# Unit 12's pair table moves from TensorE and ScalarE to GpSimd

## The chip, the cores and the metric

The kernel runs on the 8 cores of one Trainium2 chip. Each core takes one sequence of 256 tokens (two tiles of 128, t = 0 and t = 1) and all of the weights, and nothing is exchanged between cores. The metric is the device time of the slowest core in microseconds. Before the change three runs gave 79.42, 79.50 and 79.64 us, a median of 79.5 us.

The engines are named as the profile names them: PE is TensorE's matmul and PEld its weight load, DVE is VectorE, ACT is ScalarE, POOL is GpSimd, SP is SyncE.

## The reference, cut to what matters

Two attention layers and a quantised feed-forward come first; they end about 36 us into the span and the change does not touch them. What it touches is the last layer, a product-key memory with 8 heads, 32 keys per half and 1024 = 32 x 32 experts:

```python
q = (x_norm @ wq).reshape(B, T, HEADS, 2, DIM_KEY)
sim = jnp.einsum('bthpd,hkpd->pbthk', q, keys)
s1, i1 = jax.lax.top_k(sim[0], K)
s2, i2 = jax.lax.top_k(sim[1], K)
all_scores = (s1[..., :, None] + s2[..., None, :])   # K*K pair sums
final_scores, pk = jax.lax.top_k(all_scores, K)      # the best 16 of a head
hidden = gelu(x_norm . expert_down[final_idx]) * relu(final_scores)
out = sum over heads and picks of hidden * expert_up[final_idx]
```

The kernel gathers nothing. For each token and head it forms the sums of all 32 x 32 pairs, finds the threshold that the 16th best sum has, sets every sum below it to zero, adds the 8 heads up, multiplies by the gelu of all 1024 experts and projects with one matrix product.

## The kernel before, in words

A **unit** is one head of one tile: units 0 to 7 are tile 0, 8 to 15 tile 1. Its table `weight[:, u, :]` has 128 tokens x 1024 pairs. Every unit passes through four steps, on engines that are synchronised by semaphores alone; each engine works through its own list, in the order in which the code is written.

1. *Pairs*, the table of sums. A PE unit is made by four matmuls of 512 columns into one of three buffers of PSUM, two banks each (`work`, `ring[0]`, `ring[1]`; the table `slots` says which, lines 683 and 686), and ScalarE copies it to `weight` (`read_pairs`, at line 797). A unit of `POOL_UNITS` is made by GpSimd instead, by one addition of two broadcast rows of scores straight into `weight` (line 378). There is no PSUM in that way.
2. *Threshold*. VectorE finds it per tile (`tails`, `first_round`, `without_first`, `second_round`, `near`, `threshold`); GpSimd helps with `candidates` and `tail_candidates` (lines 357 to 371). The second round waits for GpSimd's `tail_candidates`.
3. *Selection*, sums below the threshold to zero. VectorE does it for 13 units in one operation (`select`, line 1381). Its two table inputs are the buffer in PSUM and `weight`, or `weight` twice (for a GpSimd unit, and for units 12 and 13). Units 0, 1 and 8 (`MASKED`) go another way: ScalarE makes a mask of zeros and ones (`above_of` line 997, `sign_of` line 1003) and GpSimd multiplies by it (`masked`, line 394).
4. *Sum over heads*. TensorE transposes and accumulates, eight 128 x 128 products to a unit (`sum_head`, line 699). Tile 0's sum is finished by units 0 and 1; tile 1 has the order 14, 10, 11, 15, 8, 12, and then 13 and 9 in halves.

After tile 0's sum VectorE multiplies by `hidden` (`weigh`, line 1390), TensorE projects (`project_out`, line 713) and VectorE writes the result (`finish`, line 1397); tile 1 ends the kernel in the same way. The gelu of the experts (`hidden_units`, line 728 on TensorE) is put between the units.

A buffer of PSUM can be written again when its reader is done. TensorE's list therefore has waits such as `selected, chosen(6)` ahead of `pairs(12)`, and `pairs_read` of units 12 and 13 ahead of `pairs(14)` and `pairs(15)`.

Of the kernel before, what the change touches and what calls it, by code (L numbers as in the profile page):

```python
# [28 lines left out]

POOL_UNITS = (0, 1, 8, 9, 10, 11)
MASKED = (0, 1, 8)


# [9 lines left out]
def flamingo_core(nc, x, ctx_1024, g_xattn, g_ffn, WK, WV, WQ, w_gate, w_up, w_down,  # L45
# [32 lines left out]

    pe_units = [u for u in range(UNITS) if u not in POOL_UNITS]
    halved = {u for u, _ in LAST_HALVES}  # L80
# [6 lines left out]
    with ExitStack() as stack:  # L87
# [3 lines left out]
        def sem(name):  # L91
# [3 lines left out]
        ring = [stack.enter_context(nc.psum_tensor(f"ring{i}", [P, NE], F32)) for i in range(2)]  # L95
# [9 lines left out]
        turned_xn = ring[1][:, 512:512 + SEQ]  # L105
        turned_split = [flat_summed.bitcast(BF16), ring[0][:].bitcast(BF16)]
        slots = {u: (work[:], ring[1][:], ring[0][:])[i % 3] for i, u in enumerate(range(2, 8))}
        slots.update({12: ring[1][:], 13: ring[0][:], 14: ring[1][:], 15: ring[0][:]})
        unit_banks = [flat_summed[:, 0:512], flat_summed[:, 512:1024], bank[0], bank[1]]
        projected = [summed[:, 0, :], ring[0][:, 0:P]]  # L110
        sums = [summed, work.rearrange("p (c t) -> p c t", t=P)]
# [149 lines left out]
        second_done, top_half_ready, slack_ready, near_ready, theta_ready, pairs_mm, pairs_read, pool_pairs, selected = map(sem, (  # L261
            "second_done", "top_half_ready", "slack_ready", "near_ready", "theta_ready", "pairs_mm", "pairs_read", "pool_pairs",
            "selected"))
# [41 lines left out]
        def _(pool):  # L305
# [62 lines left out]
            def tail_candidates(t):  # L368
                tv = top8[:, t].rearrange("p (h q) r -> p h q r", q=2)
                pool.wait_ge(tail_ready, 2 * t + 2)  # L370
                tt(cand[:, t, :, NF:NC], tail2[:, t], tv[:, :, 0, 0:1].broadcast_to([P, HEADS, NK]),
                   ALU.add).then_inc(tail_added, 1)

            def pairs(u):

                t, h = divmod(u, HEADS)
                half = sim[:, t, h * PK:(h + 1) * PK].rearrange("p (q k) -> p q k", q=2)
                tt(weight[:, u, :].rearrange("p (i j) -> p i j", j=NK),  # L378
                   half[:, 0, :].unsqueeze(2).broadcast_to([P, NK, NK]),
                   half[:, 1, :].unsqueeze(1).broadcast_to([P, NK, NK]), ALU.add).then_inc(pool_pairs, 1)  # L380
# [9 lines left out]
            def masked(u):  # L390

                n = MASKED.index(u)
                pool.wait_ge(mask_ready, n + 1)
                tt(weight[:, u, :], weight[:, u, :], mask[:, n % 2, :], ALU.mult).then_inc(pool_selected, 1)  # L394
# [11 lines left out]
            pairs(9)  # L406
            pairs(10)
            pairs(11)
            tail_candidates(1)
            masked(0)  # L410
            masked(1)
# [3 lines left out]
        def _(pe):  # L415
# [260 lines left out]
            def pairs(u):  # L676

                t, h = divmod(u, HEADS)
                i = h - SPLIT_FROM[t]
                s = slots[u]  # L680
                pe.wait_ge(splitT_ready, t + 1)
                for k in range(NE // 512):
                    mm(s[:, k * 512:(k + 1) * 512], splitT[:, t, i, :], pick_hm[:, k * 512:(k + 1) * 512],  # L683
                       start=True, stop=False)
                for k in range(NE // 512):
                    last = mm(s[:, k * 512:(k + 1) * 512], splitT[:, t, SPLIT[t] + i // 2, :],  # L686
                              pick_lo[:, h % 2, k * 512:(k + 1) * 512], start=False, stop=True)
                last.then_inc(pairs_mm, 1)
# [15 lines left out]
            def sum_head(u):  # L704
                sum_part(u, 0, range(EC))
# [16 lines left out]
            def hidden_units(n):  # L722

                if n == 0:
                    pe.wait_ge(xnT_ready, 1)
                for k in range(2):
                    c = 2 * n + k
                    last = mm(unit_banks[n][:, k * SEQ:(k + 1) * SEQ], downT[:, c * P:(c + 1) * P], xnT[:],  # L728
                              start=True, stop=True)
                last.then_inc(hidden_mm, 1)  # L730
# [34 lines left out]
            pairs(7)  # L765
            sum_head(3)
            pe.wait_ge(selected, chosen(6))
            pairs(12)
            sum_head(4)
            pe.wait_ge(selected, chosen(7))  # L770
            pairs(13)
            sum_head(5)
            pe.wait_ge(pairs_read, pe_units.index(12) + 1)
            pairs(14)
            hidden_units(2)
            hidden_units(3)
            sum_head(6)
# [18 lines left out]
        def _(act):  # L796
# [177 lines left out]
            def read_pairs(u):  # L974

                act.wait_ge(pairs_mm, pe_units.index(u) + 1)
                cp(weight[:, u, :], slots[u]).then_inc(pairs_read, 1)
# [11 lines left out]
            def above_of(u):  # L989

                n = MASKED.index(u)
                t, h = divmod(u, HEADS)
                act.wait_ge(pool_pairs, POOL_UNITS.index(u) + 1)
                act.wait_ge(minus_theta_ready, t + 1)
                if n >= 2:
                    act.wait_ge(pool_selected, n - 1)
                nc.scalar.activation(mask[:, n % 2, :], weight[:, u, :], ACT.Relu,  # L997
                                     bias=minus_theta[:, t, h:h + 1]).then_inc(mask_above, 1)

            def sign_of(u):  # L1000
                n = MASKED.index(u)
                act.wait_ge(mask_above, n + 1)
                nc.scalar.activation(mask[:, n % 2, :], mask[:, n % 2, :], ACT.Sign).then_inc(mask_ready, 1)  # L1003
# [24 lines left out]
            read_pairs(7)  # L1028
            above_of(0)
            sign_of(0)  # L1030
            read_pairs(12)
            above_of(1)
            sign_of(1)
            read_pairs(13)
# [9 lines left out]
        def _(dve):  # L1044
# [325 lines left out]
            def select(u, part=0):  # L1370

                t, h = divmod(u, HEADS)
                w = weight[:, u, :]
                if u in pe_units:
                    dve.wait_ge(pairs_read, pe_units.index(u) + 1)
                else:
                    dve.wait_ge(pool_pairs, POOL_UNITS.index(u) + 1)
                dve.wait_ge(theta_ready, t + 1)
                source = slots[u] if u in pe_units and u not in (12, 13) else w
                cols = slice(part * NE // 2, (part + 1) * NE // 2) if u in halved else slice(0, NE)  # L1380
                stt(w[:, cols], source[:, cols], theta[:, t, h:h + 1], w[:, cols], ALU.is_ge,  # L1381
                    ALU.mult).then_inc(selected, 1)
# [32 lines left out]
            near(0)  # L1415
            threshold(0)
            select(2)
            best_halves(1, 0)
            best_halves(1, 1)
            best_half(1)  # L1420
            for u in range(3, 8):
                select(u)
# [8 lines left out]
            near(1)  # L1431
            threshold(1)
            select(14)
            select(10)
            select(11)
# [18 lines left out]
def build_program(shapes):  # L1454
    nc = bass.Bass("TRN2", target_bir_lowering=False)
    args = [nc.dram_tensor(f"in_{name}", shape, mybir.dt.from_np(dtype), kind="ExternalInput").ap()
            for name, shape, dtype in shapes]
    out = nc.dram_tensor("out", shapes[0][1], F32, kind="ExternalOutput").ap()
    flamingo_core(nc, *args, out)
    return nc  # L1460
# [14 lines left out]
```

## Time and profile before

| | us |
|---|---|
| runs | 79.42, 79.50, 79.64; median 79.5 |
| the profiled execution | 79.61 |
| its span (first to last instruction) | 78.1, on core 1; cores 77.5 to 78.1 |
| PE busy | 68.6 (88%) |
| DVE busy | 59.5 (76%) |
| ACT busy | 46.7 (60%) |
| POOL busy | 32.0 (41%) |
| mean granted TensorE clock | 0.998 to 1.000 of full speed on the 8 cores |

The profiled execution is 1.5 us longer than its span, which counts from the first to the last instruction. Rows below have the start in microseconds from the start of the span, then the duration, the engine, the line, the operation, what is written and read, and the number of instructions that were merged. Consecutive matmuls overlap: four of 512 columns are followed by the next product 0.86 us after they began, although the two rows show 0.59 us each. The time of a step on TensorE is therefore read from start to start.

### The profile page before, as it was taken

What the parts mean: (1) busy time and instruction counts of PE and PEld (TensorE: products, weight loads), DVE (VectorE), ACT (ScalarE), POOL (GpSimd) and SP (SyncE); (2) the same over time, 40 slices, a digit from 0 to 9 for tenths busy, and PEclk for the clock granted to TensorE, in tenths of its full rate; (3) what the DMA queues carried; (4) which work ended last, traced back from release to release, by engine and by line L of the source; (5) the groups of instructions that cost most, each with busy time, mean ns of one, the idle gap of its engine ahead of it and who ended that gap; (6) DMA issues with size and microseconds to landing.
All of it is one profiled execution on the core that took longest, in us unless ns stands there. A gap on an engine that the chain in (4) does not pass through costs nothing.

```text
span 78.1 us, 1970 instructions; the slowest of 8 cores (77.5 to 78.1 us)
## 1 busy us (share of the span) xinstructions
PE 68.6 (88%) x540; PEld 55.7 (71%) x540; DVE 59.5 (76%) x278; ACT 46.7 (60%) x85; POOL 32.0 (41%) x45
## 2 busy tenths in 40 slices
PE   1999899899997998988693988999999999999970
PEld 1999688696695885566572553566678989999960
DVE  1463558888988887573899979996999899979640
ACT  0705447699478825547579898985999988000000
POOL 4535400042000012200098999999859915700000
PEclk9999999999999999999999999999999999999999
DMA  0756999993000000000000000000000000001001
GB/s 0 210 161 178 241 185 208 344 321 109 5 4 0 0 8 0 0 4 0 0 0 0 0 0 13 4 0 0 0 0 0 0 8 0 0 0 38 0 8 34
DMA packets 5409, 4.06 MB, mean 52 GB/s; under 512 B 277, under 2 KB 5014, under 8 KB 5398
## 3 DMA queue, kind: packets, MB, share of 16 engines
q1 hardware_dynamic: 5110, 3.80, 18.1%
q10 hardware_dynamic: 288, 0.13, 0.7%
q8 instruction: 5, 0.08, 0.4%
q14 instruction: 6, 0.05, 0.3%
HBM read 3.80 MB, written 0.13 MB: 50 GB/s over the span
## 4 chain that ended last, share of the span: by engine, by line
PE 62%; DVE 12%; issue 11%; ACT 5%; POOL 4%; DVEq 1%; ACTq 0%; POOLq 0%
PE summed L699 9%; PE work L699 9%; PE summed L421 7%; PE ring L683 5%; PE ring L686 4%; PE ring L713 2%; PE summed L713 2%; PE work L728 2%; DVE top L1317 2%; DVE hh L1233 2%; PE ring L639 1%; PE work L466 1%; POOL cand L362 1%; PE summed L498 1%; PE work L686 1%
## 5 line engine op out<-in xcount | busy, mean ns | idle before, releaser
L378 POOL TENSOR_TENSOR weight<-sim 128x1024 f32<-128x1024 f32 x6 | 11.3, 1907 | 0.0
L797 ACT ACTIVATE weight<-ring 128x1024 f32<-128x1024 f32 x8 | 8.0, 1017 | 1.4 <-PE ring L686 1.2
L1381 DVE SCALAR_TENSOR_TENSOR weight<-ring,theta,weight 128x1024 f32<-128x1024 f32 x6 | 7.6, 1281 | 1.0 <-ACT weight L797 0.9
L699 PEld LDWEIGHTS summed<-ident,weight 128*128 128x128 f32 x64 | 7.3, 141 | 1.4 <-issue 0.5
L394 POOL TENSOR_TENSOR weight<-weight,mask 128x1024 f32<-128x1024 f32 x3 | 7.2, 2408 | 2.6 <-ACT mask L1003 2.6
L699 PE MATMUL summed<-ident,weight 128*128 128x128 f32 x64 | 8.0, 273 | 0.0
L421 PE MATMUL summed<-warm_in 128*128 128x128 bf16 x51 | 5.9, 294 | 1.6 <-DVE warm_in L1050 1.6
L699 PE MATMUL work<-ident,weight 128*128 128x128 f32 x64 | 7.3, 273 | 0.0
L699 PEld LDWEIGHTS work<-ident,weight 128*128 128x128 f32 x64 | 7.1, 141 | 0.0
L421 PEld LDWEIGHTS summed<-warm_in 128*128 128x128 bf16 x51 | 5.2, 137 | 1.9 <-issue 1.6
L1381 DVE SCALAR_TENSOR_TENSOR weight<-weight,theta 128x512 f32<-128x512 f32 (+1 forms) x7 | 6.5, 974 | 0.0
L329 POOL TENSOR_TENSOR rstd<-var_eps,mhalf 128x1 f32<-128x1 f32 x2 | 1.2, 603 | 12.8 <-DVE var_eps L1098 12.8
L801 ACT ACT_TABLE_LOAD x4 | 5.1, 1283 | 2.1 <-DVE warm_in L1050 2.1
L683 PE MATMUL ring<-pick_hm,splitT 128*128 128x512 bf16 x16 | 4.7, 378 | 0.4 <-ACT splitT L797 0.3
L686 PE MATMUL ring<-pick_lo,splitT 128*128 128x512 bf16 x16 | 4.8, 378 | 0.0
L1317 DVE MAX8 top<-sim 128x8 f32<-128x32 f32 x32 | 3.3, 179 | 1.3 <-ACT sim L797 1.3
L508 PEld LDWEIGHTS work<-keysT,wqT 128*128 128x128 f32 x32 | 4.0, 192 | 0.1
L357 POOL TENSOR_TENSOR cand<-sim,top 128x256 f32<-128x256 f32 x2 | 1.3, 626 | 6.9 <-DVE top L1317 6.9
L508 PE MATMUL work<-keysT,wqT 128*128 128x32 f32 x32 | 4.0, 265 | 0.0
L386 POOL TENSOR_TENSOR floor<-floor_sq,half 128x2 f32<-128x2 f32 x1 | 0.7, 705 | 7.9 <-DVE var_eps L1085 7.9
L1133 DVE TENSOR_REDUCE w_abs<-ffn_in 128x1 f32<-128x512 f32 x3 | 2.0, 683 | 2.0 <-DMA ffn_in<-in_L_ffn_w_gate 1.2
L997 ACT ACTIVATE mask<-weight,minus_theta 128x1024 f32<-128x1024 f32 x3 | 3.4, 1145 | 0.1
(235 smaller groups left out, 175.8 us busy)
## 6 DMA issues: line engine op xcount, KB each, us to landing
wq_in<-in_L_ffn_wq SPq DMA_DIRECT2D x2, 512.0 KB, 9.0
down_in<-in_L_ffn_expert_down SPq DMA_DIRECT2D x1, 512.0 KB, 11.3
up<-in_L_ffn_expert_up SPq DMA_DIRECT2D x1, 512.0 KB, 11.7
ffn_in<-in_L_ffn_w_gate SPq DMA_DIRECT2D x1, 256.0 KB, 5.1
ffn_in<-in_L_ffn_w_up SPq DMA_DIRECT2D x1, 256.0 KB, 6.2
ffn_in<-in_L_ffn_w_down SPq DMA_DIRECT2D x1, 256.0 KB, 5.2
keys_in<-in_L_ffn_keys SPq DMA_DIRECT2D x1, 256.0 KB, 6.3
xin<-in_x SPq DMA_DIRECT2D x1, 128.0 KB, 2.7
```

The lines of the kernel that those rows point to most:

```text
L378: tt(weight[:, u, :].rearrange("p (i j) -> p i j", j=NK), half[:, 0, :].unsqueeze(2).broadcast_to([P, NK, NK]), half[:, 1, :].unsqueeze(1) ...
L394: tt(weight[:, u, :], weight[:, u, :], mask[:, n % 2, :], ALU.mult).then_inc(pool_selected, 1)
L421: mm(to, warm_in[:], warm_in[:], start=True, stop=True, skip_group_check=True)
L508: last = mm(bank[0][:, c * NK:(c + 1) * NK], wqT[:, c, :], keysT[:, h // 4, q, k0:k0 + NK], start=True, stop=True)
L683: mm(s[:, k * 512:(k + 1) * 512], splitT[:, t, i, :], pick_hm[:, k * 512:(k + 1) * 512], start=True, stop=False)
L686: last = mm(s[:, k * 512:(k + 1) * 512], splitT[:, t, SPLIT[t] + i // 2, :], pick_lo[:, h % 2, k * 512:(k + 1) * 512], start=False, stop=True)
L699: last = mm(sums[t][:, c, :], weight[:, u, c * P:(c + 1) * P], ident[:], start=(at == 0 and c % 4 == 0), stop=(at == HEADS - 1 and c % 4 = ...
L797: cp = lambda o, i: nc.scalar.activation(o, i, ACT.Copy)
L801: nc.scalar.activation(table_probe[:], minus_round[:], function)
L997: nc.scalar.activation(mask[:, n % 2, :], weight[:, u, :], ACT.Relu, bias=minus_theta[:, t, h:h + 1]).then_inc(mask_above, 1)
L1317: i = nc.vector.max(top8[:, t, 2 * h + q, :], s4[:, h, q, :])
L1381: stt(w[:, cols], source[:, cols], theta[:, t, h:h + 1], w[:, cols], ALU.is_ge, ALU.mult).then_inc(selected, 1)
```

## The change

Unit 12 joins the units that GpSimd makes, as the last of them, behind unit 11. `pairs(12)` and its wait leave TensorE's list and `read_pairs(12)` leaves ScalarE's. The buffers are dealt out anew: unit 13 gets `ring[1]`, unit 14 `ring[0]`, unit 15 `ring[1]`. The pairs of 13 and 14 stand on TensorE where those of 12 and 13 stood, and the wait for the reading of unit 12 is gone. VectorE's `select(12)` still reads `weight` twice, and waits for GpSimd where it waited for ScalarE.

```diff
-POOL_UNITS = (0, 1, 8, 9, 10, 11)
+POOL_UNITS = (0, 1, 8, 9, 10, 11, 12)
...
-        slots.update({12: ring[1][:], 13: ring[0][:], 14: ring[1][:], 15: ring[0][:]})
+        slots.update({13: ring[1][:], 14: ring[0][:], 15: ring[1][:]})
...
             pairs(11)
+            pairs(12)
             tail_candidates(1)
...
             pe.wait_ge(selected, chosen(6))
-            pairs(12)
+            pairs(13)
             sum_head(4)
             pe.wait_ge(selected, chosen(7))
-            pairs(13)
+            pairs(14)
             sum_head(5)
-            pe.wait_ge(pairs_read, pe_units.index(12) + 1)
-            pairs(14)
             hidden_units(2)
...
             sign_of(0)
-            read_pairs(12)
             above_of(1)
...
-                source = slots[u] if u in pe_units and u not in (12, 13) else w
+                source = slots[u] if u in pe_units and u != 13 else w
```

On TensorE, from the pairs of unit 12 to those of unit 15, the list before reads as follows (a pair of rows at lines 683 and 686 is one unit's pairs, a row at line 699 the sum of one or two units of eight products each, line 728 the experts):

```order
L683 MATMUL ring1<-pick_hm,splitT 128x512 x2
L686 MATMUL ring1<-pick_lo,splitT 128x512 x2
L699 MATMUL summed<-ident,weight 128x128 x8
L683 MATMUL ring0<-pick_hm,splitT 128x512 x2
L686 MATMUL ring0<-pick_lo,splitT 128x512 x2
L699 MATMUL summed<-ident,weight 128x128 x8
L683 MATMUL ring1<-pick_hm,splitT 128x512 x2
L686 MATMUL ring1<-pick_lo,splitT 128x512 x2
L728 MATMUL work<-xnT,downT 128x256 x4
L699 MATMUL summed<-ident,weight 128x128 x16
L683 MATMUL ring0<-pick_hm,splitT 128x512 x2
L686 MATMUL ring0<-pick_lo,splitT 128x512 x2
```

The same stretch of the changed list, whose lines are one higher:

```order
L684 MATMUL ring1<-pick_hm,splitT 128x512 x2
L687 MATMUL ring1<-pick_lo,splitT 128x512 x2
L700 MATMUL summed<-ident,weight 128x128 x8
L684 MATMUL ring0<-pick_hm,splitT 128x512 x2
L687 MATMUL ring0<-pick_lo,splitT 128x512 x2
L700 MATMUL summed<-ident,weight 128x128 x8
L729 MATMUL work<-xnT,downT 128x256 x4
L700 MATMUL summed<-ident,weight 128x128 x16
L684 MATMUL ring1<-pick_hm,splitT 128x512 x2
L687 MATMUL ring1<-pick_lo,splitT 128x512 x2
```

The first two pairs stand where they stood and now carry units 13 and 14. The third pair, between the sum of unit 5 and the experts, is gone, and the last one (unit 15) writes `ring[1]`.

On GpSimd, from the candidates of tile 1 to the end, the list before is:

```order
L357 TENSOR_TENSOR cand<-sim,top 128x8x32 [waits sim_ready,top8_found]
L362 TENSOR_TENSOR cand<-top 128x8x7 x2
L362 TENSOR_TENSOR cand<-top 128x8x8 x2
L349 TENSOR_TENSOR gate_rstd<-rstd,gates 128x2 [waits gates_ready]
L378 TENSOR_TENSOR weight<-sim 128x1024 x3
L371 TENSOR_TENSOR cand<-tail,top 128x8x32 [waits tail_ready]
L394 TENSOR_TENSOR weight<-weight,mask 128x1024 [waits mask_ready] x3
```

The changed list:

```order
L357 TENSOR_TENSOR cand<-sim,top 128x8x32 [waits sim_ready,top8_found]
L362 TENSOR_TENSOR cand<-top 128x8x7 x2
L362 TENSOR_TENSOR cand<-top 128x8x8 x2
L349 TENSOR_TENSOR gate_rstd<-rstd,gates 128x2 [waits gates_ready]
L378 TENSOR_TENSOR weight<-sim 128x1024 x4
L371 TENSOR_TENSOR cand<-tail,top 128x8x32 [waits tail_ready]
L394 TENSOR_TENSOR weight<-weight,mask 128x1024 [waits mask_ready] x3
```

A fourth pair table (line 378) stands ahead of `tail_candidates(1)` (line 371) and of the masking of units 0, 1 and 8 (line 394).

## Rows read from the trace of the kernel before

**Rows 1.** The page: busy time of each engine, and TensorE's granted clock by slices.

```profile
PE 68.6 (88%) x540; PEld 55.7 (71%) x540; DVE 59.5 (76%) x278; ACT 46.7 (60%) x85; POOL 32.0 (41%) x45
PEclk9999999999999999999999999999999999999999
```

**Rows 2.** The chain that ended last: its last idle time before 75 us.

```profile
56.15 0.08 issue
```

**Rows 3.** TensorE in order of time, from unit 13's pairs to the last sums.

```profile
56.23 0.59 PE L683 MATMUL ring<-pick_hm,splitT 128*128 128x512 bf16 x2
...
57.96 0.59 PE L683 MATMUL ring<-pick_hm,splitT 128*128 128x512 bf16 x2
...
58.82 1.89 PE L728 MATMUL work<-xnT,downT 128*128 128x256 f32 x8
...
62.30 0.59 PE L683 MATMUL ring<-pick_hm,splitT 128*128 128x512 bf16 x2
...
63.16 1.91 PE L699 MATMUL summed<-ident,weight 128*128 128x128 f32 x16
64.91 2.78 PE L699 MATMUL work<-ident,weight 128*128 128x128 f32 x24
67.53 1.95 PE L713 MATMUL summed<-up,gw 128*128 128x128 f32 x16
69.31 4.53 PE L699 MATMUL work<-ident,weight 128*128 128x128 f32 x40
```

**Rows 4.** GpSimd in order of time, from unit 10's pairs to its last instruction.

```profile
52.52 1.90 POOL L378 TENSOR_TENSOR weight<-sim 128x1024 f32<-128x1024 f32 x1
54.39 1.91 POOL L378 TENSOR_TENSOR weight<-sim 128x1024 f32<-128x1024 f32 x1
57.43 0.64 POOL L371 TENSOR_TENSOR cand<-tail,top 128x256 f32<-128x256 f32 x1 [1.14 <-DVE tail L1326]
58.02 4.71 POOL L394 TENSOR_TENSOR weight<-weight,mask 128x1024 f32<-128x1024 f32 x2
65.29 2.47 POOL L394 TENSOR_TENSOR weight<-weight,mask 128x1024 f32<-128x1024 f32 x1 [2.56 <-ACT mask L1003]
```

**Rows 5.** ScalarE in order of time, from unit 12's copy to unit 8's mask.

```profile
56.61 1.01 ACT L797 ACTIVATE weight<-ring 128x1024 f32<-128x1024 f32 x1
...
59.71 1.92 ACT L797 ACTIVATE weight<-ring 128x1024 f32<-128x1024 f32 x2
...
62.47 0.23 ACT L986 ACTIVATE minus_theta<-theta 128x8 f32<-128x8 f32 x1
...
64.09 1.06 ACT L1003 ACTIVATE mask<-mask 128x1024 f32<-128x1024 f32 x1
```

**Rows 6.** VectorE in order of time, from tile 1's second round to tile 0's result.

```profile
59.81 0.26 DVE L1356 MAX8 second<-cand 128x8 f32<-128x94 f32 x1
...
61.58 0.17 DVE L1368 TENSOR_REDUCE theta<-near 128x8 f32<-128x16 f32 x1
...
63.05 1.28 DVE L1381 SCALAR_TENSOR_TENSOR weight<-weight,theta 128x1024 f32<-128x1024 f32 x1
...
64.24 1.28 DVE L1381 SCALAR_TENSOR_TENSOR weight<-weight,theta 128x1024 f32<-128x1024 f32 x1
...
65.44 1.22 DVE L1390 TENSOR_TENSOR gw<-summed,hidden 128x1024 f32<-128x1024 f32 x1
...
69.58 0.35 DVE L1397 SCALAR_TENSOR_TENSOR y<-summed,gate_rstd,xs 128x128 f32<-128x128 f32 x1 [0.54 <-PE summed L713]
```

**Rows 7.** In order of time: GpSimd's normalisation, and the TensorE turn that waits for it.

```profile
42.11 0.61 POOL L344 TENSOR_TENSOR xhat<-xhat,rstd 128x256 f32<-128x256 f32 x1
...
42.87 0.41 PE L719 MATMUL ring<-ident,xhat 128*128 128x128 f32 x2 [1.27 <-POOL xhat L344]
```

**Rows 8.** Groups by line on VectorE: 38.9 to 42 us, then 56.31 to 57.4 us.

```profile
L1326 DVE MATCH_REPLACE8 tail<-top,sim 128x32 f32<-128x32 f32 x8 | 1.3, 176 | 0.0
...
L1326 DVE MATCH_REPLACE8 tail<-top,sim 128x32 f32<-128x32 f32 x6 | 1.0, 176 | 0.0
```

## The prediction

> **What bounds the kernel now.** I read the page first. TensorE is the busiest engine, at 88% of the span, and its granted clock shows a 9, 90% of full speed or more, in all 40 slices [rows 1]. Then the chain of waits: from 44 us on it runs along TensorE alone, and the last moment before 75 us in which TensorE does nothing is the 0.08 us at 56.15 [rows 2]. Then TensorE in order of time [rows 3]: from 56.23 each step begins where the one before left off, up to the sums that begin at 69.31. So behind 56.23 a microsecond of TensorE's work is a microsecond of the kernel, until another engine comes late. Last I read the three engines that hand something to TensorE in that stretch, for how late each may come: GpSimd [rows 4], ScalarE [rows 5], VectorE [rows 6].
>
> **What leaves TensorE.** Four matmuls of 512 columns. Unit 14's pairs begin at 57.96 and the experts behind them at 58.82 [rows 3], so a unit's pairs cost 0.86 us. Units 13 and 14 take the places of 12 and 13; the second of these keeps its start at 56.23, because it waits for the selection of unit 7, which the change leaves alone. What vanishes is the third place, at 57.96. The experts, the sums of 6 and 7, the pairs of 15 and the sum of unit 0 all move 0.86 us forward. The sums of 0 and 1 begin at 63.16 and the next sum at 64.91, 0.875 us each, so TensorE came to unit 1 at 64.04, and comes there at 63.18.
>
> **What leaves ScalarE.** The copy at 56.61; the two like it at 59.71 take 1.92 us for two [rows 5], so about 0.9 us from start to start. ScalarE is later than nobody here. Units 13 and 14 are copied from 58.81 and 59.71 on, and unit 15's pairs, which wait for 13's copy, come up at 61.44. This edit is worth nothing by itself.
>
> **What GpSimd gains.** One table of pairs. Two starts in a row are 52.52 and 54.39 [rows 4], 1.87 us apart. Unit 11 begins at 54.39, so unit 12 begins at 56.26, and the next instruction at 58.13 instead of 57.43. GpSimd had idled 1.14 us there, waiting for VectorE's tails, so 1.14 us of the 1.87 are hidden and 0.70 (58.13 less 57.43) are passed on:
>
> - `tail_candidates(1)` ends at 58.13 + 0.64 = 58.77. VectorE's second round, which needs it, begins at 59.81 [rows 6]. The cover is 1.04 us and the threshold at 61.58 stays where it is. Were the cover gone, every later selection would be late by the excess.
> - The masking of 0 and 1 began at 58.02 and took 4.71 for both. It begins at 58.72 and ends at 63.43 instead of 62.73. Its masks are ready early enough: ScalarE is 0.9 us ahead.
> - Unit 8's masking waits for ScalarE's mask, not for GpSimd, and TensorE takes unit 8 behind unit 15, at about 69.8, against an end at 67.76 before. Nothing to pay there.
>
> **The new wait.** TensorE comes to unit 1 at 63.18, and GpSimd is done at 63.43. To this the handover is added: GpSimd's normalisation ended at 42.72 and the turn that waited for it began at 42.87, 0.15 us [rows 7]; the longest near it is 0.27 us, from the end of the projection (69.31) to the result that waited for it (69.58) [rows 3, 6]. So unit 1's sum begins between 63.58 and 63.70, and TensorE waits 0.40 to 0.52 us. Queued behind this wait are all the sums of tile 1. Of the 0.86 us, 0.34 to 0.46 are left.
>
> **Does that rest reach the end?** Unit 1's sum at 63.64 in place of 64.04, then three sums of 0.87 to 67.13, which was 67.53. Their inputs are there: the selections of 10 and 11 end at 64.33 and 65.52 [rows 6], while the sums come up at 65.39 and 66.26. The projection needs VectorE's product, which begins at 65.44 and takes 1.22, so 66.66. It begins at 67.13, the result of tile 0 at 69.18; before, VectorE had waited 0.54 us for it [rows 6] and now waits 0.14. The four half selections behind it move by the same 0.40, and so do the last sums, the last products and the output. Sum: 0.86 less 0.46 is 0.40 us.
>
> **VectorE beside GpSimd.** The tails of tile 1 now run beside a table of pairs. Tile 0's ran beside GpSimd's candidates, at 176 ns each, and tile 1's six of 56.31 and later beside nothing, at 176 too [rows 8]. So nothing is charged. The other new neighbours are unit 1's masking, until 63.43, and the selection of unit 10, which begins at 63.05 and reads `weight` twice. Before, the masking was over at 62.73. One row has such a pair: unit 8's masking began at 65.29, while the selection of unit 11 (64.24 to 65.52) was running, and took 2.47 us where the two before took 4.71 / 2 = 2.36 [rows 4, 6]. GpSimd lost about 0.1 us in an overlap of 0.15 to the next start on VectorE at 65.44. There VectorE was first; here GpSimd is. The bounds: VectorE waits the 0.38 us, which costs nothing, since the selection of 11 would end at 65.9 and the product at 67.04, still ahead of the projection; or GpSimd waits, which is the third rival. I take the first end, because in the row the engine that was running was not held up (1.28 us for 11 as for 10).
>
> The Trainium skill has a rule on this: "SBUF — State Buffer", section "Who interferes with whom", says that a VectorE instruction with two SBUF inputs and a GpSimd instruction that reads SBUF share a port, that whichever starts first holds it for the whole instruction, and that the other is blocked. The row at 65.29 agrees, for the case that VectorE is first; by the rule GpSimd, first at 63.05, would not be delayed and the sum stays at 0.40.
>
> **The forecast.** 79.61 - 0.40 = 79.21 us for an execution like the profiled one. That one is 0.11 above the median of the runs, so 79.1 us against 79.5.
>
> **The rivals.**
>
> 1. *The port's loss is spread, or the handover is longer.* If the overlap costs GpSimd as in the row, 0.1 lost in 0.15 to 0.23 us, its last 0.38 us are stretched by 0.2 to 0.3. The gain is 0.1 to 0.2: 79.3 to 79.4. For it: the only row of this pair shows a loss on GpSimd's side. Against it: there VectorE had the port already.
> 2. *GpSimd's delay does not bind.* If unit 1's masking were finished by 63.0, the whole 0.86 would come through until VectorE's product binds: 78.65. The durations of line 394 speak against it.
> 3. *Slower: the selections of 10 and 11 take the port from unit 1's masking.* Place: 63.05. GpSimd has 0.38 us left and resumes at 64.24 or, as the two selections follow each other without a gap, at 65.44. Unit 1's sum then begins at 64.8 or 66.0, against 64.04 before: 0.75 or 1.9 us later, 80.25 or 81.4. It decides once the masking is stretched by more than 0.40. For it: VectorE's instruction was not slowed in the one row. Against it: GpSimd is in the middle of its instruction.
> 4. *Slower: unit 8's masking gets in front of the selection of 11.* ScalarE's chain for unit 8 hangs on the threshold (end 61.75); its first step began at 62.47 behind other work [rows 5, 6] and can begin at 61.85, so the masking comes at 65.29 - 0.62 = 64.67. The selection of 11 begins at 64.24, or at 64.6 if that of 10 was held up by 0.38. If GpSimd is first, VectorE waits until about 67.0 and the end comes some 2 us later, 81.5. That is the same port rule of the Trainium skill ("SBUF — State Buffer", "Who interferes with whom") turned against the change. The order of starts, closer than 0.1 us in one case only, speaks against it.
>
> **How the numbers follow.** Forecast 0.60, rival 1 (and any other small loss) 0.20, rival 2 0.03, rival 3 0.13, rival 4 0.04. A difference of 0.3% is 0.24 us, about what a measurement of this kernel can tell from none. The forecast's 0.34 to 0.46 lies above that by 0.1 to 0.2 only, so I give 0.05 of it to "the same": faster 0.58, same 0.25, slower 0.17. The forecast's own range, with the 0.11 us by which the runs differ among themselves, is 78.9 to 79.3; rival 1 and no change reach to 79.75; the lower end takes in part of rival 2. 78.7 to 79.9 leaves out rivals 3 and 4.
>
> **What the profile after must show.** On TensorE: no third pair between the sum of unit 5 and the experts, which begin near 57.96 (counting from the same second pair at 56.23); an idle time of 0.3 to 0.5 us ahead of unit 1's sum, released by GpSimd. On GpSimd: four tables without a gap, no idle time ahead of `tail_candidates(1)`, masking of 0 and 1 of 4.7 us together, ending near 63.4. On VectorE: the second round without a wait, the wait ahead of tile 0's result down from 0.54 to about 0.1. I am wrong if unit 1's masking takes clearly over 2.4 us, if the second round waits for GpSimd, or if TensorE doesn't wait for unit 1 at all.

## The result, and the profile after

The changed kernel takes 79.36 us (median of 18 runs) against 79.65 us before (18 runs beside them): the ratio is 0.9957, 95% interval 0.9940 to 0.9973, so 0.34 us faster (0.22 to 0.48). Forecast were 79.1 us against a median of 79.5, 0.40 us. A second comparison of the same two kernels, with the experiments below, gave 0.9992 (0.9959 to 1.0025) and told nothing from no change: a run's time is that of its slowest core, and what the cores do before tile 1's threshold differs from core to core, by 0.6 to 0.8 us in most of those traces and by 1.9 us in one (the threshold ended between 61.0 and 63.0 us).

The traces are sharper than the times. From the end of tile 1's threshold to the end of the last result all eight cores of a profile agree within 0.05 us in every kernel here but one (experiment 3); this time, **the tail**, is used below. Before, with the threshold at 61.58 + 0.17 [rows 6] and the last result at 75.78:

```profile
75.78 0.35 DVE L1397 SCALAR_TENSOR_TENSOR y<-ring,gate_rstd,xs 128x128 f32<-128x128 f32 x1 [1.07 <-PE ring L713]
```

76.13 less 61.75 is 14.38 us. After, by VectorE in order of time:

```profile
61.55 0.17 DVE L1366 TENSOR_REDUCE theta<-near 128x8 f32<-128x16 f32 x1
61.82 1.28 DVE L1379 SCALAR_TENSOR_TENSOR weight<-ring,theta,weight 128x1024 f32<-128x1024 f32 x1
63.02 1.47 DVE L1379 SCALAR_TENSOR_TENSOR weight<-weight,theta 128x1024 f32<-128x1024 f32 x1
64.42 1.27 DVE L1379 SCALAR_TENSOR_TENSOR weight<-weight,theta 128x1024 f32<-128x1024 f32 x1
65.61 1.21 DVE L1388 TENSOR_TENSOR gw<-summed,hidden 128x1024 f32<-128x1024 f32 x1
...
69.14 0.35 DVE L1395 SCALAR_TENSOR_TENSOR y<-summed,gate_rstd,xs 128x128 f32<-128x128 f32 x1
...
75.33 0.35 DVE L1395 SCALAR_TENSOR_TENSOR y<-ring,gate_rstd,xs 128x128 f32<-128x128 f32 x1 [1.07 <-PE ring L714]
```

75.68 less 61.72 is 13.96 us on this core, 13.93 to 13.96 on the eight, where it was 14.38 to 14.39: about 0.44 us less. The selection of unit 10 (at 63.02) takes 1.47 us where it took 1.28 [rows 6].

TensorE after (all times of this trace are some 0.03 us earlier than before: the second pairs began at 56.23 and now begin at 56.20):

```profile
56.20 0.59 PE L684 MATMUL ring<-pick_hm,splitT 128*128 128x512 bf16 x2
...
57.93 1.89 PE L729 MATMUL work<-xnT,downT 128*128 128x256 f32 x8
...
61.41 0.59 PE L684 MATMUL ring<-pick_hm,splitT 128*128 128x512 bf16 x2
...
62.27 1.04 PE L700 MATMUL summed<-ident,weight 128*128 128x128 f32 x8
63.56 1.06 PE L700 MATMUL summed<-ident,weight 128*128 128x128 f32 x8 [0.25 <-POOL weight L394]
64.46 2.78 PE L700 MATMUL work<-ident,weight 128*128 128x128 f32 x24
67.08 1.95 PE L714 MATMUL summed<-up,gw 128*128 128x128 f32 x16
68.87 4.53 PE L700 MATMUL work<-ident,weight 128*128 128x128 f32 x40
```

The experts stand 1.73 us behind the second pairs, where they stood 2.59 behind them [rows 3]: the 0.86 us are gone. The threshold did not move against TensorE's list: it begins 5.35 us behind the second pairs in both traces (61.58 less 56.23 and 61.55 less 56.20), so the fourth table cost VectorE nothing before the tail begins. Ahead of unit 1's sum there is a wait that rows 3 does not have, released by GpSimd. Its true size is from start to start: unit 0's sum began at 62.27 and needs 0.87, so TensorE was there at 63.14 and began at 63.56, 0.42 us later. GpSimd after:

```profile
52.49 5.68 POOL L378 TENSOR_TENSOR weight<-sim 128x1024 f32<-128x1024 f32 x3
58.10 0.65 POOL L371 TENSOR_TENSOR cand<-tail,top 128x256 f32<-128x256 f32 x1
58.70 4.72 POOL L394 TENSOR_TENSOR weight<-weight,mask 128x1024 f32<-128x1024 f32 x2
64.61 3.31 POOL L394 TENSOR_TENSOR weight<-weight,mask 128x1024 f32<-128x1024 f32 x1 [1.20 <-ACT mask L1002]
```

The idle time of 1.14 us [rows 4] is filled, unit 1's masking ends at 63.42 instead of 62.73, and unit 8's takes 3.31 us instead of 2.47. The chain of waits, which ran along TensorE alone from 47.67 us on, now runs along GpSimd up to that masking and along TensorE from there:

```profile
61.03 2.40 POOL weight L394
63.42 0.14 issue
63.56 1.06 PE summed L700 x8
```

### The profile page after: what moved, and what is told of

The parts are those of the page before. It is cut to its first block, busy times and chain, and to the rows that moved or that the text cites. A ratio compares the mean times of both kernels' runs of the same rounds, so it can differ in the third digit from the quotient of the medians.

```text
span 77.6 us, 1955 instructions; the slowest of 8 cores (76.9 to 77.6 us)
## 1 busy us (share of the span) xinstructions
PE 67.4 (87%) x532; PEld 55.2 (71%) x536; DVE 59.6 (77%) x278; ACT 45.9 (59%) x84; POOL 34.8 (45%) x46
## 4 chain that ended last, share of the span: by engine, by line
PE 42%; POOL 26%; issue 13%; DVE 11%; ACT 3%; DVEq 1%; POOLq 0%; ACTq 0%
POOL weight L378 15%; PE work L700 9%; PE summed L422 7%; POOL weight L394 3%; POOL cand L362 3%; PE ring L714 2%; PE summed L714 2%; PE work L509 2%; DVE top L1315 2%; POOL cand L371 2%; PE ring L524 2%; PE ring L640 1%; PE summed L700 1%; PE work L422 1%; POOL cand L357 1%
## 5 line engine op out<-in xcount | busy, mean ns | idle before, releaser
L378 POOL TENSOR_TENSOR weight<-sim 128x1024 f32<-128x1024 f32 x7 | 13.2, 1917 | 0.0
L394 POOL TENSOR_TENSOR weight<-weight,mask 128x1024 f32<-128x1024 f32 x3 | 8.0, 2692 | 1.2 <-ACT mask L1002 1.2
L796 ACT ACTIVATE weight<-ring 128x1024 f32<-128x1024 f32 x7 | 7.0, 1020 | 1.4 <-PE ring L687 1.2
L684 PE MATMUL ring<-pick_hm,splitT 128*128 128x512 bf16 x13 | 3.9, 378 | 0.6 <-ACT splitT L796 0.3
L687 PE MATMUL ring<-pick_lo,splitT 128*128 128x512 bf16 x13 | 3.9, 378 | 0.1
L1002 ACT ACTIVATE mask<-mask 128x1024 f32<-128x1024 f32 x3 | 3.2, 1058 | 0.3
```

Source lines behind the costliest of these rows:

```text
L378: tt(weight[:, u, :].rearrange("p (i j) -> p i j", j=NK), half[:, 0, :].unsqueeze(2).broadcast_to([P, NK, NK]), half[:, 1, :].unsqueeze(1) ...
L796: cp = lambda o, i: nc.scalar.activation(o, i, ACT.Copy)
```

## The experiments

**Theory A**: 0.86 us leave TensorE, 0.42 of them are lost in the wait for unit 1's masking, and nothing else is lost. **Theory B**: the rest is held back somewhere else (by VectorE or behind it), or a table on GpSimd costs by itself. On the port between VectorE and GpSimd: the one that comes first holds it and the other waits, or (**theory C**) GpSimd is the one that yields.

### 1. No table for unit 12 at all

```diff
-POOL_UNITS = (0, 1, 8, 9, 10, 11, 12)
+POOL_UNITS = (12, 0, 1, 8, 9, 10, 11)
...
             pick_rows()
+            nc.gpsimd.memset(weight[:, 12, :], 1.0).then_inc(pool_pairs, 1)
...
-            pairs(12)
             tail_candidates(1)
```

> The changed kernel without the pairs of unit 12: its table is a constant that GpSimd writes near 9 us, so unit 12's part of the result is left out; TensorE, ScalarE and VectorE run the changed lists. Theory A (0.86 us leave TensorE, about 0.4 of it is lost in the wait for unit 1's masking, nothing else is lost): the masking of 0 and 1 ends 0.7 us earlier, near 62.7 us, TensorE does not wait ahead of unit 1, unit 10's selection is back at 1.28 us, and the kernel is 0.3 to 0.4 us faster than the changed one (from there VectorE's product for tile 0 binds), 0.7 to 0.8 against before, a ratio near 0.990. Theory B (the rest of the 0.86 us is held by VectorE or by work behind, GpSimd's delay has no part in it): as the changed kernel, ratio 0.9957.

Measured: 0.9939 of before (0.9906 to 0.9973), 79.16 us; the tail is 13.73 us on all eight cores, 0.22 less than the changed kernel's. TensorE's rows:

```profile
62.52 1.91 PE L700 MATMUL summed<-ident,weight 128*128 128x128 f32 x16
64.27 2.78 PE L700 MATMUL work<-ident,weight 128*128 128x128 f32 x24
67.02 2.02 PE L714 MATMUL summed<-up,gw 128*128 128x128 f32 x16
68.88 4.53 PE L700 MATMUL work<-ident,weight 128*128 128x128 f32 x40
```

VectorE's product for tile 0:

```profile
65.66 1.22 DVE L1388 TENSOR_TENSOR gw<-summed,hidden 128x1024 f32<-128x1024 f32 x1
```

The sums of 0 and 1 are one row again, without a wait, and unit 10's selection took 1.27 us. So GpSimd's delay is what the wait is made of, and theory B falls for it. But the 0.42 us do not all come back: the sums of tile 1 now end at 66.89 (three of 0.87 from 64.27), the projection waits for VectorE's product (until 66.88) and begins at 67.02, and from its start to the next sum it takes 1.86 us where it took 1.79. My 0.3 to 0.4 was too much by 0.1 to 0.2: behind VectorE's product 0.2 us are lost in all, where I had counted at most 0.1.

### 2. A table for nobody in the kernel before

```diff
+        unread = sb("unread", [P, NE])
...
             pairs(11)
+            extra = sim[:, 1, 4 * PK:5 * PK].rearrange("p (q k) -> p q k", q=2)
+            tt(unread[:].rearrange("p (i j) -> p i j", j=NK),
+               extra[:, 0, :].unsqueeze(2).broadcast_to([P, NK, NK]),
+               extra[:, 1, :].unsqueeze(1).broadcast_to([P, NK, NK]), ALU.add)
             tail_candidates(1)
```

> The kernel before, with one more pair table on GpSimd behind unit 11 that nobody reads or waits for; TensorE, ScalarE and VectorE have the lists of before. Theory A: TensorE comes to unit 1 at 64.04 us, 0.45 us behind the delayed masking (63.43 and 0.15 for the handover), so it waits for nothing and the time is that of before, within 0.1 us (ratio 0.999 to 1.001), although unit 10's selection takes 1.47 us as in the changed kernel. Theory B (one more table on GpSimd costs by itself, through VectorE or the port): 0.2 to 0.45 us slower, ratio 1.0025 to 1.006.

Its four runs, 79.33 to 88.0 us, decided nothing, so it ran again:

> The kernel before with one more table on GpSimd that nobody reads, timed again because four runs of it spread from 79.3 to 88.0 us. Theory A: the time of before, ratio 0.999 to 1.001, with 14.38 us from the end of tile 1's threshold to the end of the last result. Theory B (a table on GpSimd costs by itself): ratio 1.0025 to 1.006.

Measured: 1.0018 (0.9984 to 1.0052), which holds the time of before and also the lower part of theory B. The traces decide: the tail is 14.38 to 14.39 us on all eight cores in both profiles, that of before to 0.01 us. Nor does the table cost anything ahead of the tail: TensorE's experts begin 2.91 to 2.93 us before the end of the threshold on all cores, as before the change. GpSimd and VectorE in the first profile:

```profile
58.76 4.69 POOL L395 TENSOR_TENSOR weight<-weight,mask 128x1024 f32<-128x1024 f32 x2
...
63.09 1.44 DVE L1386 SCALAR_TENSOR_TENSOR weight<-weight,theta 128x1024 f32<-128x1024 f32 x1
```

The masking ends at 63.45 as in the changed kernel and unit 10's selection is held up as there (1.44 us), but TensorE comes to unit 1 only at 64.08 and waits for nothing. Both delays are free as long as TensorE has its 0.86 us of work: that work is the cover that the expectation named. So theory B falls for the table as well.

### 3. Unit 12's table behind the masking

```diff
-            pairs(12)
             tail_candidates(1)
             masked(0)
             masked(1)
+            pairs(12)
```

> The changed kernel with unit 12's pairs behind the masking of units 0 and 1 on GpSimd. Theory A with the port (whichever starts first holds it, and a VectorE instruction with two SBUF inputs waits for it): the masking ends near 62.7, the table runs from 62.7 to 64.6, unit 10's selection comes at 63.0 and takes 2.5 to 2.7 us instead of 1.47, every VectorE step behind it is 1.1 to 1.2 us late, and the projection of tile 0 begins near 68.0: 0.8 to 1.0 us slower than the changed kernel, 0.4 to 0.6 slower than before, ratio 1.005 to 1.008. Theory C (GpSimd is the one that yields, or both merely slow down a little): TensorE's wait ahead of unit 1 is gone and VectorE keeps its times: 0.3 us faster than the changed kernel, ratio near 0.991.

Measured: 1.0645 of before (1.0607 to 1.0683), 84.65 us. That is far more than the 0.4 to 0.6 us against before that the theory gave, and it is the run that taught most. On a core whose clock stayed at full speed the tail is 17.17 us, 2.79 more than before. VectorE and GpSimd on that core (3):

```profile
62.56 2.63 DVE L1379 SCALAR_TENSOR_TENSOR weight<-weight,theta 128x1024 f32<-128x1024 f32 x1
...
65.11 3.36 DVE L1379 SCALAR_TENSOR_TENSOR weight<-weight,theta 128x1024 f32<-128x1024 f32 x1
```

```profile
57.53 4.70 POOL L394 TENSOR_TENSOR weight<-weight,mask 128x1024 f32<-128x1024 f32 x2
62.20 1.90 POOL L378 TENSOR_TENSOR weight<-sim 128x1024 f32<-128x1024 f32 x1
64.15 3.25 POOL L394 TENSOR_TENSOR weight<-weight,mask 128x1024 f32<-128x1024 f32 x1
```

The table holds up unit 10's selection, 2.63 us as expected. Then unit 8's masking comes at 64.15, waits behind that selection, and is served as soon as it is done: unit 11's selection, which stands right behind unit 10's on VectorE, finds the port taken until the masking ends at 67.40 and lasts 3.36 us, 2.08 more than alone. That is the collision of the prediction's fourth rival, at the price it was given (some 2 us), in a kernel where I had not looked for it: the expectation ended with unit 10. Theory C falls: GpSimd's table kept its 1.90 us.

The rest up to 84.65 us is TensorE's clock. TensorE waited 0.74 and 2.2 us for the two selections, here on core 3:

```profile
65.33 1.06 PE L700 MATMUL work<-ident,weight 128*128 128x128 f32 x8 [0.74 <-DVE weight L1379]
68.62 1.06 PE L700 MATMUL work<-ident,weight 128*128 128x128 f32 x8 [2.22 <-DVE weight L1379]
```

Behind these waits four of the eight cores show a lower granted clock, here core 2 in stretches:

```profile
65.30:68.60 3.30, 1.06 (x8) 0.86 (x8) 3.30 (x2) 0.00 (x0) 2.15 (x1) 0.85 0.00 0
68.60:70.40 1.80, 1.73 (x8) 1.76 (x9) 1.80 (x2) 0.00 (x0) 0.00 (x0) 0.50 0.03 9
70.40:74.00 3.60, 3.60 (x18) 3.60 (x18) 1.65 (x2) 0.00 (x0) 0.00 (x0) 0.50 0.00 0
74.00:78.50 4.50, 4.50 (x42) 4.49 (x40) 3.61 (x7) 0.00 (x0) 0.00 (x0) 0.95 0.06 16
```

(The columns are the stretch, its length, the busy times of PE, PEld, DVE, ACT and POOL, the granted clock, and the DMA.) From 68.6 to 74.0 the clock is 0.50, the lower of its two levels, and that core's tail is 19.63 us. Core 3 waited as long and kept 1.00; why some cores keep the clock and others do not, these runs do not show. In the other four runs of this kernel five to eight cores have a mean granted clock of 0.98 or less, so the slowest core pays for it in every run.

### 4. The sum of unit 14 ahead of unit 1's

```diff
-            sum_head(1)
             pe.wait_ge(hidden_ready, EC // 2)
             sum_head(14)
+            sum_head(1)
...
-                dve.wait_ge(head_summed, HEADS if t == 0 else UNITS + 2 * (j // 2))
+                dve.wait_ge(head_summed, HEADS + 1 if t == 0 else UNITS + 2 * (j // 2))
```

> The changed kernel with the sum of unit 14 ahead of the sum of unit 1 on TensorE, nothing else. Theory A: the wait for unit 1's masking (0.4 us from start to start) is gone, a shorter one of about 0.2 us for the selection of unit 14 (ends at 63.1) takes its place, and the projection begins 0.15 to 0.2 us earlier, where the product on VectorE binds: 0.1 to 0.2 us faster than the changed kernel, 0.5 to 0.6 against before, ratio 0.992 to 0.994. Theory B (the wait ahead of unit 1 covers nothing that counts): as the changed kernel, ratio 0.9957.

Measured: 0.9959 (0.9927 to 0.9990); the tail is 13.89 to 13.94 us, mostly 13.90: 0.04 less than the changed kernel. The mechanism came as said, the size did not:

```profile
62.22 1.04 PE L700 MATMUL summed<-ident,weight 128*128 128x128 f32 x8
63.20 1.07 PE L700 MATMUL work<-ident,weight 128*128 128x128 f32 x8
64.10 1.04 PE L700 MATMUL summed<-ident,weight 128*128 128x128 f32 x8
64.97 1.91 PE L700 MATMUL work<-ident,weight 128*128 128x128 f32 x16
66.89 2.02 PE L714 MATMUL summed<-up,gw 128*128 128x128 f32 x16
68.75 4.53 PE L700 MATMUL work<-ident,weight 128*128 128x128 f32 x40
```

The wait ahead of unit 1 is gone, the one for unit 14 is 0.1 us, and the projection, which waits for VectorE's product (65.53 + 1.21 = 66.74), begins 0.13 us earlier than in the changed kernel (5.23 us behind the end of the threshold instead of 5.36). But it takes 1.86 us to the next sum in place of 1.79, as in experiment 1: behind a wait the projection costs TensorE some 0.07 us more than behind TensorE's own work. 0.13 less 0.07 is 0.06, which is what the tail lost on these two cores (13.96 to 13.90). The product is late because unit 10's selection is still held up, so the next two attack that.

### 5 and 6. Unit 1's masking earlier, alone and with experiment 4

```diff
             candidates(1)
-            gate_scale()
             pairs(9)
...
             masked(1)
+            gate_scale()
             masked(8)
```

> The changed kernel with GpSimd's small product of gate and rstd (0.19 us, 0.15 from start to start, at 50.5 us) moved behind the masking of unit 1, into GpSimd's idle time there. In the traces so far, the time from the end of tile 1's threshold to the end of the last result is the same on all cores within 0.03 us: 14.38 before, 13.94 changed. Theory A (GpSimd's end of unit 1's masking is what TensorE waits for, and its overlap with unit 10's selection what VectorE waits for): the masking ends 0.15 us earlier, TensorE's wait shrinks by 0.15, unit 10's selection from 1.47 to about 1.33 us, and that time becomes 13.79 to 13.80: 0.15 us faster than the changed kernel, 0.6 against before, ratio near 0.9925. Theory B (the wait at unit 1 hides another that ends at the same time): 13.90 or more.

> Both: the product of gate and rstd behind unit 1's masking on GpSimd, and the sum of unit 14 ahead of that of unit 1 on TensorE. With the sum of unit 14 first alone, the time from the end of tile 1's threshold to the end of the last result was 13.90, since VectorE's product for tile 0 then comes last; that product stands behind unit 10's selection, which the masking holds up by 0.17 to 0.19 us. Theory A: the hold falls to about 0.04, and the time becomes 13.73 to 13.77, near the 13.73 of the kernel whose table for unit 12 was a constant: 0.2 us faster than the changed kernel, 0.6 to 0.65 against before, ratio near 0.992. Theory B (the hold of the selection does not carry to the end): 13.88 to 13.90, as with the sum of unit 14 first alone.

Measured: alone 0.9934 of before (0.9907 to 0.9961), 79.19 us, tail 13.79 to 13.81; with experiment 4, 0.9937 (0.9904 to 0.9970), 79.09 us, tail 13.77 to 13.81. Alone it gives what theory A said: the masking ends 0.15 us earlier against the threshold, the selection is held up by 0.05 only, and the tail is 0.14 shorter. GpSimd, VectorE and TensorE in experiment 5 (threshold's end at 61.66):

```profile
58.47 4.71 POOL L394 TENSOR_TENSOR weight<-weight,mask 128x1024 f32<-128x1024 f32 x2
```

```profile
62.96 1.33 DVE L1379 SCALAR_TENSOR_TENSOR weight<-weight,theta 128x1024 f32<-128x1024 f32 x1
```

```profile
66.85 1.95 PE L714 MATMUL summed<-up,gw 128*128 128x128 f32 x16
68.64 4.53 PE L700 MATMUL work<-ident,weight 128*128 128x128 f32 x40
```

TensorE in experiment 6 (threshold's end at 61.65):

```profile
66.75 2.02 PE L714 MATMUL summed<-up,gw 128*128 128x128 f32 x16
68.61 4.53 PE L700 MATMUL work<-ident,weight 128*128 128x128 f32 x40
```

The two together give nothing more: the projection begins 0.09 us earlier than in experiment 5, but behind a wait, and takes 1.86 us to the next sum where it took 1.79. The expectation of 13.73 to 13.77 was missed by up to 0.04 us: experiment 1's 13.73 already holds the longer projection, and the hold of the selection was 0.04 to 0.07 us rather than 0.04. What the moved product of 2 columns met is a row of its own:

```profile
63.13 1.22 POOL L349 TENSOR_TENSOR gate_rstd<-rstd,gates 128x2 f32<-128x2 f32 x1
```

It took 0.19 us at its old place. Here unit 10's selection (62.96, 1.33 us) had the port, and GpSimd waited for it, in time that it has.

### 7. The changed kernel beside them

> The changed kernel once more, beside the others on the same chip: ratio 0.9945 to 0.9965, 13.93 to 13.96 us from the end of tile 1's threshold to the end of the last result.

Measured: 0.9992 (0.9959 to 1.0025), tail 13.93 to 13.96. The ratio missed what I expected, the tail did not. By the spans of all cores in all runs of this comparison, the median core took 77.7 us before (33 runs), 77.2 here (12), 77.1 in experiment 5 (12) and 77.8 in experiment 2's second timing (12). So experiments 5 and 6, whose tails agree, are the fastest kernels here that compute everything, 0.14 us ahead of the changed one by the tail; by the times alone this is not shown for experiment 5 or 6, since their intervals overlap that of the changed kernel.

## Why the prediction was right

- *The chain before* was read too far back: the prediction has it on TensorE alone from 44 us on, but it passes through ScalarE until 47.43. From 47.67 on it is TensorE's, which is all that the sum uses:

```profile
46.61 0.82 ACT splitT L797
47.43 0.24 issue
47.67 0.59 PE ring L683 x2
```

- *What TensorE gives up* was 0.86 us, and is 2.59 less 1.73, 0.86.
- *What GpSimd passes on*: forecast a start of `tail_candidates(1)` at 58.13 and an end of the masking at 63.43; seen at 58.10 and 63.42 in a trace that is 0.03 earlier. Taking the starts from row to row, rather than the durations, made this exact. VectorE's second round began at 59.79 without a wait, and the cover of 1.04 us held.
- *The new wait*: forecast 0.40 to 0.52 us with a handover of 0.15 to 0.27; seen 0.42 with a handover of 0.14. The lower end, that of the row in which the same two engines meet [rows 7], was the nearer one.
- *The rest to the end*: forecast 0.34 to 0.46, taken 0.40; seen 0.44 in the tail and 0.34 (0.22 to 0.48) in the times. Experiments 1 and 2 show the two halves apart: without GpSimd's delay the tail is 13.73, and with GpSimd's delay alone it is 14.38. The 79.36 us themselves lie a little above the forecast's own 78.9 to 79.3, because the kernel before took 79.65 us beside it and not 79.5; it is the difference that was forecast.
- *VectorE's wait ahead of tile 0's result* was to fall from 0.54 to 0.14. It fell to nothing: unit 10's selection was held up by 0.19 us, so VectorE comes last there itself. It cost nothing in this kernel, as the first bound said, and about 0.1 us in experiment 4 (13.90 against the 13.79 of experiment 6).
- *The port*: VectorE waits for GpSimd, the end that I took. The size was half of the 0.38 us that I gave as its bound, 0.19. The sentence of the prediction that the gain could be 0.1 to 0.2 because the loss is spread (rival 1), and rival 3, fall with the profile after, where the masking of 0 and 1 took 4.72 us against 4.71 [rows 4], and with experiment 3: in every overlap the engine that came first kept its time.
- *Rival 4* did not come here, by a margin of 0.2 us: unit 8's masking came at 64.61, unit 11's selection at 64.42. In experiment 3 the order is the other way round. Of the four it was given the smallest chance but one, and it is the trap of this stretch.
- *Rival 2*, the full 0.86, has no part: the masking ended at 63.42, and even with no table for unit 12 at all the tail fell by 0.65 only, so its 78.65 us was out of reach.

## What to carry to other kernels

Where an engine that works without a gap gives a step away, what comes back is the step less the wait at the first thing the receiver now hands over late; both can be read from the old trace by start-to-start times, and here that was right to 0.04 us. Look then not only for idle time on the receiver but for small instructions ahead of the late hand-over that nobody waits for yet: moving one of 0.15 us was worth as much as it was long. And before work goes to GpSimd beside VectorE, list which VectorE instructions read two tables from SBUF in that stretch: a table placed in a gap that looked free made the tail 2.8 us longer, and the kernel 6% slower with the clock that fell on some cores behind the waits.

## What the runs showed of the hardware

GpSimd and a VectorE selection with both tables in SBUF do not run side by side; a selection with one table in PSUM does (unit 14's, 1.28 to 1.29 us beside GpSimd's work in every trace). If VectorE comes second, it is late by the overlap with GpSimd's recorded span less about 0.2 us: 0.19 of 0.40 after the change, 1.35 of 1.54 and 2.08 of 2.29 in experiment 3. If GpSimd comes second, it is late by nearly the whole time to VectorE's next start: 0.93 of 1.00 us (3.31 less the 2.38 of a masking alone) after the change, 0.1 of 0.15 before [rows 4, 6]. The Trainium skill says the same in "SBUF — State Buffer", section "Who interferes with whom": whichever starts first has the port for the whole instruction, and the other is blocked. These traces agree on who waits, and the sizes are theirs. What no row before had shown is the order among those that wait: in experiment 3, on all eight cores, VectorE's selection, which had waited for the table, went ahead of GpSimd's next instruction, and the masking, which then waited, went ahead of VectorE's next. The two engines took turns there, and one collision became two.

TensorE needed about 0.07 us more for the projection where it began behind a wait: 1.86 us from its start to the next sum in experiments 1, 4 and 6, against 1.79 in the kernels in which it began behind TensorE's own work. For a sum of eight products it was 0.03: unit 1's, behind its wait after the change, took 0.90 us to the next one (63.56 to 64.46) where 0.87 is usual.
